# Row maxima kept on the chip's rows and picked by a constant, in an attention stage with another order of its steps

## The chip, the cores and the metric

The kernel runs on one core of one Trainium2 chip. The metric is the device time of one execution in microseconds; three runs gave 753.36, 757.16 and 757.61, so the median is 757.16. A profiled execution took 753.97 us.

## The reference

Two transformer layers on x of 4 sequences of 256 tokens with 256 features, float32. Each layer is `x = x + attn(layernorm(x))` and then `x = x + ffn(layernorm(x))`. The change touches attention alone:

```python
q = einsum(x, Wq) + bq          # 16 heads of 16 features
kg, vg = x @ Wk + bk, x @ Wv + bv   # 4 groups; 4 query heads share one
scores = einsum('bhqd,bhkd->bhqk', q, k) / sqrt(16)
scores = where(causal, -inf, scores)
attn = softmax(scores, axis=-1)
out = einsum('bhqk,bhkd->bhqd', attn, v)
```

Layer 1 also multiplies the result by `Wo` and adds `bo`. The feed-forward of layer 0 is a routed mixture of 8 experts with 2 shared ones, that of layer 1 one network with 8 low-rank experts.

## The kernel before

The program is written out by hand: each engine (PE for TensorE, DVE for VectorE, ACT for ScalarE, POOL for GpSimd, SP for the DMA queue) has its own list of instructions, which it runs in that order, and semaphores join the lists. `attention(l)` is PE's list of one layer, `attend(l)` DVE's, `stacked(l)` and `softmax(l)` ACT's, `causal_zeros(l)` POOL's, `maxima(sp, l)` SP's.

**Head.** `ln` norms x in two halves of four tiles: DVE takes moments, POOL raises to the power -0.5 (`rstd`, L388), DVE multiplies (`ln_norm`, L842). PE turns both halves (`features`), before the projections. `low` on POOL (L392) makes the low parts of weights.

**Ramp.** `qkv(l, h, i)` projects one of three outputs for one half h of the tokens; `qkv_high` on ACT and `qkv_low` on DVE split it into a high and a low part. `replicate` copies keys and queries into the layout of `KS` and `QS`, with PSUM banks by `REP_BANKS`; ACT's `replicated` brings each out. There are 26 (`REP`), 13 for each half.

**Loop.** A step n of eight treats two pairs `st` = 2n and 2n + 1 (sequence b = st // 4, group g = st % 4). Scores are computed twice. First with queries on the partitions, to find the maximum of each row: `scores_late` (queries 128 to 255) and `scores_early` (0 to 127), with three PSUM banks `A_BANKS` for units of two slots; DVE takes the maxima (`max_late`, `max_early`, L872). Once a sequence is through, `transposed_max(b)` turns `MX`, ACT's `neg_max` makes the negative (`nmh`, L591), DVE's `neg_low` its low part (`nml`, L891), and two DMAs of SP bring both to `NEGM` (L258, L260), rows 0 and 1 and rows 64 and 65, laid out head by head on one row. Then with keys on the partitions: `scores_all_queries` and `scores_late_queries`, with the three banks `B_BANKS`; a matmul of a constant of ones with `NEGM` adds the negative maximum (L1446, L1463). ACT takes exponentials (L611), POOL zeroes what is above the diagonal (L421, L431), `values` multiplies by the values (L1478, L1481), ACT brings that out (`values_out`, L626), `values_to_tokens` turns it (L1490), DVE's `finish` divides.

Heads lie in two row halves of 64 partitions (`rows_of`), which is why matmuls come in pairs, one for each slot. `max_taken` and `exp_taken` hold the second slot of a unit until the first slot of the unit before has been drained.

## Time and profile before

| | |
|---|---|
| median of three runs | 757.16 us |
| profiled execution | 753.97 us, span 752.2 us |
| PE busy | 654.4 us (87%) |
| DVE busy | 377.4 us (50%) |
| ACT busy | 271.8 us (36%) |
| POOL busy | 227.0 us (30%) |
| mean granted PE clock | 0.968 |
| attention of layer 0 | from about 11 to 108 us |
| attention of layer 1 | from about 397 to 495 us |

Busy shares are of the whole span; what a change in the attention is worth has to be read from its stretch. Rows of a timeline give the start, the duration, the engine, the line, the operation, its output and inputs, and in brackets the idle time of the engine before it with what ended it. Rows of the same line are merged, so a duration can cover several instructions (x7). Matmuls overlap, so the distance of two starts says more than a duration. A float32 matmul appears as two records.

### The profile page before, as it was taken

The numbers are of one execution on the slowest core, as the hardware profiler recorded it, in microseconds if no ns is written. First come the engines' busy times: TensorE is split into PE (matmuls) and PEld (weight loads), VectorE is DVE, ScalarE is ACT, GpSimd is POOL, SyncE is SP. The second block draws the span as 40 slices with busy tenths as digits, with TensorE's granted clock in tenths as the row PEclk, the third lists the DMA queues.
The fourth block names the chain that finished last, engine by engine and source line by source line (L and its number), as shares of the span: only waits on it lengthen the run. The fifth ranks groups of instructions, "written<-read, shape, count | busy, mean of one in ns | idle before, by whom it ended". The sixth has DMA issues, their size and how long they took to land.

```text
span 752.2 us, 10180 instructions
## 1 busy us (share of the span) xinstructions
PE 654.4 (87%) x3601; PEld 466.9 (62%) x3601; DVE 377.4 (50%) x821; ACT 271.8 (36%) x486; POOL 227.0 (30%) x252
## 2 busy tenths in 40 slices
PE   3989877999989999999937898867699999799994
PEld 2655535778756666666625555454478887588873
DVE  7555643753353333333236655466934446944444
ACT  3455554334311121212125365533543333233331
POOL 7023450167102212121242033323723231723210
PEclk9999999999999999999977999897999999999999
DMA  2000089573222121212140000012011212011200
GB/s 78 1 3 3 5 263 409 188 261 111 116 78 42 29 43 29 43 35 38 19 114 1 2 3 3 3 64 104 1 43 42 85 44 83 0 64 64 71 0 29
DMA packets 20881, 49.18 MB, mean 65 GB/s; under 512 B 2400, under 2 KB 13792, under 8 KB 20832
## 3 DMA queue, kind: packets, MB, share of 16 engines
q1 hardware_dynamic: 16752, 43.37, 16.9%
q0 software_dynamic: 4080, 5.15, 4.1%
q8 instruction: 31, 0.51, 0.3%
q14 instruction: 18, 0.15, 0.1%
HBM read 37.82 MB, written 10.43 MB: 64 GB/s over the span
## 4 chain that ended last, share of the span: by engine, by line
PE 74%; DVE 14%; ACT 6%; issue 2%; POOL 2%; DMA 1%; SPq 0%; DVEq 0%; POOLq 0%
PE PB L1634 11%; PE PB L1285 10%; PE PB L1287 10%; PE PB L1286 10%; PE PB L1684 7%; PE PB L1723 5%; PE PB L1642 3%; ACT P L611 2%; DVE XNP L842 2%; DVE MX L872 2%; PE PB L1677 2%; PE PB L1478 2%; PE PB L1364 2%; PE PB L1394 2%; PE PB L1444 1%
## 5 line engine op out<-in xcount | busy, mean ns | idle before, releaser
L392 POOL TENSOR_TENSOR W1L<-W1R,W1H 128x1024 fp32r<-128x1024 f32 (+1 forms) x28 | 52.0, 1859 | 109.7 <-ACT W1H L536 109.7
L872 DVE TENSOR_REDUCE MX<-PB 128x2 f32<-128x512 f32 (+1 forms) x96 | 61.8, 686 | 45.6 <-PE PB L1398 37.2
L1634 PE MATMUL PB<-WE,XGT 128*128 x184 | 82.9, 593 | 0.4 <-issue 0.4
L481 POOL DMA_INDIRECT total<-RY,out_row x23 | 36.0, 1567 | 154.0 <-DVE RY L1145 154.0
L611 ACT ACTIVATE P<-PB 128x512 f32<-128x512 f32 x96 | 52.3, 598 | 46.7 <-PE PB L1446 44.3
L706 ACT ACTIVATE RHT<-PB 128x512 f32<-128x512 f32 x23 | 13.7, 597 | 140.3 <-PE PB L1677 140.3
L1684 PE MATMUL PB<-WE,RHT 128*128 x230 | 55.7, 389 | 0.8 <-ACT RHT L706 0.8
L1233 DVE TENSOR_TENSOR XM<-SK,PB 128x512 f32<-128x512 f32 x28 | 19.2, 686 | 74.0 <-PE PB L1287 42.1
L421 POOL TENSOR_SCALAR_AFFINE_SELECT P<-P 128x256 f32<-128x256 f32 x64 | 26.2, 410 | 97.8 <-ACT P L611 95.4
L536 ACT ACTIVATE XKh<-XK 128x512 fp32r<-128x512 f32 x42 | 26.4, 632 | 78.0 <-DVE XK L1239 76.8
L1634 PEld LDWEIGHTS PB<-WE,XGT 128*128 128x128 f32 x184 | 33.3, 190 | 33.8 <-issue 33.7
L1684 PEld LDWEIGHTS PB<-WE,RHT 128*128 128x128 f32 x230 | 41.8, 190 | 12.5 <-issue 7.7
L1304 PE MATMUL PB<-ident,XNP 128*128 128x128 f32 x80 | 16.0, 367 | 36.4 <-DVE XNP L842 36.4
L1137 DVE COPY RHT<-PB 128x128 f32<-128x128 f32 x23 | 6.7, 292 | 63.4 <-PE PB L1677 63.4
L1304 PEld LDWEIGHTS PB<-ident,XNP 128*128 128x128 f32 x80 | 12.9, 191 | 38.8 <-DVE XNP L842 27.8
L828 DVE TENSOR_TENSOR XKl<-XK,XKh 128x512 fp32r<-128x512 f32 x42 | 29.6, 708 | 14.4 <-ACT XKh L536 13.9
L1285 PE MATMUL PB<-XKh,W1H 128*128 128x512 f32 x84 | 33.1, 394 | 1.6 <-DVE XKl L828 1.6
L1287 PE MATMUL PB<-XKl,W1H 128*128 128x512 f32 x84 | 32.8, 390 | 0.0
L1286 PE MATMUL PB<-XKh,W1L 128*128 128x512 f32 x84 | 32.7, 389 | 0.0
L392 POOL TENSOR_TENSOR WL<-WR,WH 128x768 fp32r<-128x768 f32 x10 | 18.7, 1871 | 46.2 <-ACT WH L536 46.2
L1285 PE MATMUL PB<-XTh,WH 128*128 128x512 f32 x80 | 31.8, 397 | 0.5 <-ACT counts L671 0.5
L1287 PE MATMUL PB<-XTl,WH 128*128 128x512 f32 x80 | 31.4, 392 | 0.0
(274 smaller groups left out, 1599.9 us busy)
## 6 DMA issues: line engine op xcount, KB each, us to landing
WE<-in_we SPq DMA_DIRECT2D x16, 960.0 KB, 7.5
W1R<-in_w SPq DMA_DIRECT2D x14, 768.0 KB, 4.4
WR<-in_w SPq DMA_DIRECT2D x10, 384.0 KB, 3.4
slots<-empty SPq DMA_DIRECT2D x1, 2990.0 KB, 11.6
XG<-slots SPq DMA_DIRECT2D x23, 130.0 KB, 2.1
X<-in_x SPq DMA_DIRECT2D x4, 256.0 KB, 3.9
total<-X SPq DMA_DIRECT2D x1, 1024.0 KB, 4.7
X<-total SPq DMA_DIRECT2D x4, 256.0 KB, 3.5
```

The source lines that it names most:

```text
L392: g.tensor_tensor(dst, src, f32(hi), ALU.subtract).then_inc(sem(then), 1)
L481: g.indirect_dma_start(out=total0, out_offset=bass.IndirectOffsetOnAxis(ap=out_row[:, i % 4:i % 4 + 1], axis=0), in_=RY[:, i % 2, :], in_o ...
L611: a.activation(dst(slot), src, ACT.Exp, scale=D ** -0.5).then_inc(sem("exp"), 1)
L828: v.tensor_tensor(dst, src, f32(hi), ALU.subtract).then_inc(sem(then), 1)
L872: v.tensor_reduce(out_(slot), bank_view(PB[A_BANKS[(2 * unit + slot) % 3]][:]), axis=AX.X, op=ALU.max)\
L1285: mm(out_, wh, xh, start=start, stop=False)
L1286: mm(out_, wl, xh, start=False, stop=False)
L1287: return mm(out_, wh, xl, start=False, stop=stop)
L1304: last = nc.tensor.transpose(bank(kt)[:, tsl(t)], XN[:, 4 * h + t, tsl(kt)], ident[:])
L1634: last = mm(PB[3 * (j % 2) + n][:], XGT[:, j % 2, kt, :], cols_of(ev, kt * WGU + n * 512, 512), start=kt == 0, stop=kt == KT - 1)
L1684: last = mm(PB[7][:, 128:128 + H], RHT[:, i % 2, k, :], cols_of(before, KT * WGU + k * H, H), start=k == 0, stop=k == IT0 - 1)
L1723: last = mm(PB[w][:], a_, b_[:, w, 1, et, :], start=False, stop=(et == ET - 1 and b_ is MAl), skip_group_check=True)
```

## The change

Negative maxima no longer go through DMAs. `MX` gets 32 columns, of which 16 are used, and `transposed_max` multiplies it four times with the identity, into four groups of 32 PSUM partitions. ACT writes the negative of all 128 rows to `NM`; DVE overwrites groups 1 and 3 with the low part. `HOT`, a constant that POOL builds in `head_rows` by one memset and four selects, has for each pair number one row of ones in each group, so a matmul `HOT` x `NM` adds the row of that head; it takes one matmul of 256 columns for each head in `scores_all_queries` and one of 128 in `scores_late_queries`. `NEGM`, `ones`, `nmh`, `nml` and their waits go, and with them SP's `maxima`. The low parts are counted by `nm_lo`, which PE now awaits.

The order of PE's list changes, in the ramp and in the loop, and the lists of ACT and DVE with it; `REP_IN_STEPS` says which replications stand where in a step. The second half's projections use banks 2, 3 and 1.

```diff
@@ -59,18 +59,21 @@
 NEG = -1e30
 A_BANKS = (4, 5, 6)
 B_BANKS = (7, 0, 1)
-QKV_BANKS = ((4, 5, 6), (7, 0, 1))
+QKV_BANKS = ((4, 5, 6), (2, 3, 1))
 QKV_ORDER = (2, 0, 1)
 REP = [(h, what, n) for h in range(NC)
        for what, n in [(w, m) for g in range(G) for w, m in (("K", g), ("Q", 2 * g), ("Q", 2 * g + 1))] + [("V", 0)]]
 NREP = len(REP) // NC
-REP_BANKS = (2, 3, 7, 0, 1, 2, 3, 7, 0, 1, 2, 3, 2,
-             3, 2, 3, 2, 3, 2, 3, 3, 3, 2, 2, 2, 3)
+REP_BANKS = (2, 3, 7, 0, 1, 2, 3, 7, 0, 1, 2, 3, 7,
+             2, 3, 2, 3, 2, 3, 3, 3, 3, 2, 2, 2, 3)
+REP_IN_STEPS = {(0, "late"): (13,), (0, "masked"): (14, 15), (0, "early"): (16, 17), (0, "end"): (18,),
+                (1, "late"): (19,), (1, "masked"): (20,), (1, "early"): (21,),
+                (2, "late"): (22,), (2, "masked"): (23,), (2, "early"): (24,), (3, "masked"): (25,)}
 N_SEL = 6
 UNITS = 3 * B * G // 2
-N_CONST = 8 + E
+N_CONST = 6 + E
 def two_layers(nc, x, wqkv0, bqkv0, wqkv1, bqkv1, wo, bo, wr, w0, we, a13, w1, out):
...
         bqkv = sb("bqkv", [128, 2, 3])
-        MX = sb("MX", [128, 2, 2, NH])
+        MX = sb("MX", [128, 2, 2, 32])
         rden = sb("rden", [128, 2, NH])
         logits = sb("logits", [128, NT, E])
         rt = [sb(f"rt{i}", [128, NT, E]) for i in range(4)]
...
@@ -143,7 +145,8 @@
         QS = at(32, "QS", [128, PAIRS, T], F32R)
         KS = at(0, "KS", [128, G, T], F32R)
-        NEGM = at(64, "NEGM", [128, 2, PAIRS, S], F32R)
+        NM = at(64, "NM", [128, 2, S], F32R)
+        HOT = at(68, "HOT", [128, PAIRS, 128], F32R)
         SEL = at(80, "SEL", [128, 2 * 2 * G * 128], F32R)
         SELQ = SEL[:, 0:2 * G * 128].rearrange("p (z n c) -> p z n c", z=2, n=G)
         SELK = SEL[:, 2 * G * 128:].rearrange("p (z n c) -> p z n c", z=2, n=G)
...
@@ -246,19 +247,6 @@
             return slice(t * 128, (t + 1) * 128)
-        def maxima(sp, l):
-            sp.wait_ge(sem("negm_zero"), l + 1)
-            for b in range(B):
-                sp.wait_ge(sem("nm_hi"), 4 * l + b + 1)
-                if b >= 2:
-                    for slot in range(2):
-                        sp.wait_ge(sem(f"b_mm{slot}"), UNITS * l + 6 * (b - 1))
-                sp.dma_start(f32(NEGM[0:65:64, b % 2, :, :]), f32(nmh[:])).then_inc(sem(f"negm{b % 2}"), 16)
-                sp.wait_ge(sem("nm_lo"), 4 * l + b + 1)
-                sp.dma_start(f32(NEGM[1:66:64, b % 2, :, :]), f32(nml[:])).then_inc(sem(f"negm{b % 2}"), 16)
         def ffn0_dmas(sp):
             def slices(a, z):
                 for it in range(a, z):
...
@@ -391,22 +376,22 @@
             def low(dst, src, hi, then):
                 g.tensor_tensor(dst, src, f32(hi), ALU.subtract).then_inc(sem(then), 1)
-            g.memset(f32(NEGM[:]), 0.0).then_inc(sem("negm_zero"), 1)
+            def head_rows(l):
+                g.memset(f32(HOT[:]), 0.0).then_inc(sem("hot"), 1)
+                for i, first in enumerate((0, 32, 72, 104)):
+                    pool.wait_ge(sem("hot"), 5 * l + i + 1)
+                    g.affine_select(out=HOT[:], in_=f32(HOT[:]), compare_op=ALU.not_equal, fill=1.0, base=-first,
+                                    pattern=[[-1, PAIRS], [0, 128]], channel_multiplier=1).then_inc(sem("hot"), 1)
             ln(0)
             pool.wait_ge(sem("wq_hi0"), 1)
             low(wql[:], wqr[:], wqh[:], "wq_lo0")
             g.memset(VAP[:], 1.0).then_inc(sem("va_ones"), 1)
-            g.memset(f32(ones[:]), 0.0).then_inc(sem("ones_zero"), 1)
-            pool.wait_ge(sem("ones_zero"), 1)
-            for s in range(2):
-                g.memset(f32(ones[64 * s:64 * s + 2, :]), 1.0).then_inc(sem("const"), 1)
-            pool.wait_ge(sem("const"), 8)
+            head_rows(0)
+            pool.wait_ge(sem("const"), 6)
             for e in range(E):
                 g.memset(iota[:, :, e:e + 1], float(e)).then_inc(sem("const"), 1)
-            def negm_zero():
-                g.memset(f32(NEGM[:]), 0.0).then_inc(sem("negm_zero"), 1)
             def causal_zeros(l):
                 def seen(unit):
...
@@ -585,20 +570,21 @@
             def neg_max(l, b):
                 act.wait_ge(sem("max_T"), 4 * l + b + 1)
-                if b:
-                    act.wait_ge(sem(f"negm{(b - 1) % 2}"), 64 * l + 32 * ((b - 1) // 2 + 1))
-                a.activation(nmh[:], PB[A_BANKS[2]][0:16, 0:S], ACT.Copy, scale=-1.0).then_inc(sem("nm_hi"), 1)
+                if b >= 2:
+                    for slot in range(2):
+                        act.wait_ge(sem(f"b_mm{slot}"), UNITS * l + 6 * (b - 1))
+                a.activation(NM[:, b % 2, :], PB[A_BANKS[2]][:, 0:S], ACT.Copy, scale=-1.0).then_inc(sem("nm_hi"), 1)
             def stacked(l):
                 for i in range(3):
                     qkv_high(l, 0, i)
-                replicated(l, 0, NREP)
-                for i in range(3):
+                replicated(l, range(NREP))
+                qkv_high(l, 1, 0)
+                neg_max(l, 0)
+                for i in range(1, 3):
                     qkv_high(l, 1, i)
-                neg_max(l, 0)
-                replicated(l, NREP, NREP + 3)
             def softmax(l):
                 def exponentials(unit, dst, j, users):
@@ -626,18 +612,17 @@
                     a.activation(OTS[:, n % 2, :], PB[2 + n % 2][:], ACT.Copy).then_inc(sem("ot_in"), 1)
                 for n in range(B * G // 2):
-                    r = NREP + 3 * (n + 1)
                     on_all_queries(2 * n)
-                    if r < len(REP):
-                        replicated(l, r, r + 1)
-                    on_late_queries(n)
+                    replicated(l, REP_IN_STEPS.get((n, "late"), ()))
                     if n:
                         values_out(n - 1)
-                    if r + 1 < len(REP):
-                        replicated(l, r + 1, r + 3)
+                    on_late_queries(n)
+                    for place in ("masked", "early"):
+                        replicated(l, REP_IN_STEPS.get((n, place), ()))
                     if n % 2 and (n + 1) // 2 < B:
                         neg_max(l, (n + 1) // 2)
                     on_all_queries(2 * n + 1)
+                    replicated(l, REP_IN_STEPS.get((n, "end"), ()))
                 values_out(B * G // 2 - 1)
             select(0)
...
@@ -886,10 +871,10 @@
                 def neg_low(b):
                     dve.wait_ge(sem("nm_hi"), 4 * l + b + 1)
-                    if b:
-                        dve.wait_ge(sem(f"negm{(b - 1) % 2}"), 64 * l + 32 * ((b - 1) // 2 + 1))
-                    v.scalar_tensor_tensor(out=nml[:], in0=PB[A_BANKS[2]][0:16, 0:S], scalar=-1.0, in1=f32(nmh[:]),
-                                           op0=ALU.mult, op1=ALU.subtract).then_inc(sem("nm_lo"), 1)
+                    for lows in (slice(32, 64), slice(96, 128)):
+                        v.scalar_tensor_tensor(out=NM[lows, b % 2, :], in0=PB[A_BANKS[2]][lows, 0:S], scalar=-1.0,
+                                               in1=f32(NM[lows, b % 2, :]), op0=ALU.mult, op1=ALU.subtract)\
+                         .then_inc(sem("nm_lo"), 1)
                 def finish(n):
...
                 max_early(1)
-                qkv_low(l, 1, 0)
                 neg_low(0)
-                qkv_low(l, 1, 1)
-                qkv_low(l, 1, 2)
+                for i in range(3):
+                    qkv_low(l, 1, i)
                 max_late(4)
                 for n in range(B * G // 2):
                     if 2 * n + 5 < B * G:
                         max_late(2 * n + 5)
                         max_early(n + 2)
+                    if n:
+                        finish(n - 1)
+                    if n % 2 and (n + 1) // 2 < B:
+                        neg_low((n + 1) // 2)
                     if 2 * n + 6 < B * G:
                         max_late(2 * n + 6)
-                    if n % 2 and (n + 1) // 2 < B:
-                        neg_low((n + 1) // 2)
                     if l and n >= 4:
                         for t in range(2 * (n - 4), 2 * (n - 4) + 2):
                             v.tensor_tensor(X[:, t, :], X[:, t, :], bob[:], ALU.add).then_inc(sem("x_bo"), 1)
-                    if n:
-                        finish(n - 1)
                     if l == 0 and n == 5:
                         dve.wait_ge(sem("x_att0"), 4)
...
-                    pe.wait_ge(sem("rep_act"), len(REP) * l + 8 + i)
+                    pe.wait_ge(sem("rep_act"), len(REP) * l + NREP - 1)
                 over_h(PB[QKV_BANKS[h][i]][:], lambda kt: wqh[:, kt, tsl(m)], lambda kt: wql[:, kt, tsl(m)], h)\
                     .then_inc(sem("qkv_mm"), 1)
-            def replicate(l, first, last_):
-                for n in range(first, last_):
+            def replicate(l, ns):
+                for n in ns:
                     h, what, k = REP[n]
                     bank = PB[REP_BANKS[n]]
                     before = [m for m in range(n) if REP_BANKS[m] == REP_BANKS[n]]
...
+                    if n == NREP:
+                        pe.wait_ge(sem("kvf"), 2 * l + 2)
                     if n == NREP + 9:
                         pe.wait_ge(sem("att"), 8 * l + 1)
...
@@ -1422,7 +1412,9 @@
                 def transposed_max(b):
                     pe.wait_ge(sem("max"), 48 * l + 12 * (b + 1))
                     for qt in range(2):
-                        last = nc.tensor.transpose(PB[A_BANKS[2]][0:16, tsl(qt)], MX[:, b % 2, qt, :], ident[:])
+                        for i in range(4):
+                            last = mm(PB[A_BANKS[2]][32 * i:32 * i + 32, tsl(qt)], MX[:, b % 2, qt, :], ident[:],
+                                      start=True, stop=True)
                     last.then_inc(sem("max_T"), 1)
                 def banks_for_exp(unit):
@@ -1438,13 +1430,16 @@
                     unit, b, g = 3 * (st // 2) + 2 * (st % 2), st // G, st % G
                     q, banks = b * S, banks_for_exp(unit)
                     if g == 0:
-                        pe.wait_ge(sem(f"negm{b % 2}"), 64 * l + 32 * (b // 2 + 1))
+                        pe.wait_ge(sem("nm_lo"), 2 * (4 * l + b + 1))
                     for slot, r in enumerate(rows_of):
                         exp_taken(unit, slot)
                         mm(banks[slot][:], KS[r, g, q:q + 128], QS[r, 2 * g:2 * g + 2, q:q + S], start=True, stop=False)
-                    for slot, r in enumerate(rows_of):
-                        mm(banks[slot][:], ones[r, :], NEGM[r, b % 2, 2 * g:2 * g + 2, :], start=False, stop=True)\
-                            .then_inc(sem(f"b_mm{slot}"), 1)
+                    for j in range(2):
+                        for slot, r in enumerate(rows_of):
+                            last = mm(banks[slot][:, j * S:(j + 1) * S], HOT[r, 2 * g + j, :], NM[r, b % 2, :],
+                                      start=False, stop=(j == 1))
+                            if j:
+                                last.then_inc(sem(f"b_mm{slot}"), 1)
                 def scores_late_queries(n):
...
-                    for slot, r in enumerate(rows_of):
-                        mm(banks[slot][:], ones[r, :], NEGM[r, b % 2, p:p + 4, 128:256], start=False, stop=True)\
-                            .then_inc(sem(f"b_mm{slot}"), 1)
+                    for i in range(4):
+                        for slot, r in enumerate(rows_of):
+                            last = mm(banks[slot][:, tsl(i)], HOT[r, p + i, :], NM[r, b % 2, 128:256],
+                                      start=False, stop=(i == 3))
+                            if i == 3:
+                                last.then_inc(sem(f"b_mm{slot}"), 1)
                 def values(st):
@@ -1471,7 +1469,7 @@
                         pe.wait_ge(sem("att"), 8 * l + n - 1)
                     if g % 2 == 0 and n < 4:
-                        pe.wait_ge(sem("rep_act"), len(REP) * l + (19, 22, 25, 26)[n])
+                        pe.wait_ge(sem("rep_act"), len(REP) * l + (18, 22, 25, 26)[n])
                     pe.wait_ge(sem("zeroed"), 48 * l + 6 * n + (6 if st % 2 else 4))
                     q0 = (g % 2) * S
                     for i in range(4):
...
@@ -1494,48 +1492,47 @@
                 features(l)
                 for i in range(3):
                     qkv(l, 0, i)
-                replicate(l, 0, 6)
+                replicate(l, range(6))
                 pe.wait_ge(sem("const"), N_CONST)
                 pe.wait_ge(sem("qkv_lo"), 6 * l + 3)
                 pe.wait_ge(sem("kvf"), 2 * l + 1)
                 scores_late(0)
-                replicate(l, 6, 9)
+                replicate(l, range(6, 9))
                 scores_late(1)
+                replicate(l, range(9, 12))
                 scores_early(0)
-                replicate(l, 9, 12)
                 scores_late(2)
+                replicate(l, (12,))
                 scores_late(3)
                 scores_early(1)
-                replicate(l, 12, NREP)
-                for i in range(3):
-                    qkv(l, 1, i)
+                qkv(l, 1, 0)
+                transposed_max(0)
+                qkv(l, 1, 1)
                 scores_late(4)
-                transposed_max(0)
-                replicate(l, NREP, NREP + 3)
-                pe.wait_ge(sem("qkv_lo"), 6 * l + 6)
-                pe.wait_ge(sem("kvf"), 2 * l + 2)
+                qkv(l, 1, 2)
+                pe.wait_ge(sem("hot"), 5 * (l + 1))
                 for n in range(B * G // 2):
-                    r = NREP + 3 * (n + 1)
+                    scores_all_queries(2 * n)
                     if 2 * n + 5 < B * G:
                         scores_late(2 * n + 5)
-                        scores_early(n + 2)
-                    scores_all_queries(2 * n)
-                    if r < len(REP):
-                        replicate(l, r, r + 1)
-                    scores_late_queries(n)
+                    replicate(l, REP_IN_STEPS.get((n, "late"), ()))
                     if n:
                         values(2 * n - 1)
-                    if r + 1 < len(REP):
-                        replicate(l, r + 1, r + 2)
+                    if n == 0:
+                        pe.wait_ge(sem("qkv_lo"), 6 * l + 6)
+                    scores_late_queries(n)
+                    replicate(l, REP_IN_STEPS.get((n, "masked"), ()))
+                    if 2 * n + 5 < B * G:
+                        scores_early(n + 2)
+                    replicate(l, REP_IN_STEPS.get((n, "early"), ()))
+                    if n:
+                        values_to_tokens(n - 1)
+                    scores_all_queries(2 * n + 1)
+                    if n % 2 and (n + 1) // 2 < B:
+                        transposed_max((n + 1) // 2)
                     if 2 * n + 6 < B * G:
                         scores_late(2 * n + 6)
-                    if r + 1 < len(REP):
-                        replicate(l, r + 2, r + 3)
-                    if n % 2 and (n + 1) // 2 < B:
-                        transposed_max((n + 1) // 2)
-                    scores_all_queries(2 * n + 1)
-                    if n:
-                        values_to_tokens(n - 1)
+                    replicate(l, REP_IN_STEPS.get((n, "end"), ()))
                     values(2 * n)
                 values(B * G - 1)
                 values_to_tokens(B * G // 2 - 1)
```

## Rows read from the trace of the kernel before

**Rows 1.** Stretch table, loop: span, busy PE PEld DVE ACT POOL, clock, DMA share, GB/s.

```profile
45.50:94.80 49.30, 42.85 (x453) 25.35 (x448) 28.45 (x54) 27.55 (x54) 17.17 (x36) 1.00 0.03 9
```

**Rows 2.** Waits of TensorE, 36 to 110 us: total us, times, longest us.

```profile
PE PB L1413 <- DVE MX L872: 4.1, 6, 0.7
...
PE PB L1459 <- ACT P L611: 2.3, 4, 0.6
```

**Rows 3.** Timeline of TensorE, one step: start us, us, line, operation [idle before].

```profile
80.44 0.58 PE L1444 MATMUL PB<-QS,KS 64*128 64x512 f32 x1
...
84.08 0.40 PE L1446 MATMUL PB<-NEGM,ones 64*128 64x512 f32 x2
84.41 0.66 PE L1490 MATMUL PB<-ident,OTS 128*128 128x128 f32 x4
84.99 0.63 PE L1478 MATMUL PB<-P,VAP 128*17 128x256 f32 x8
85.44 0.40 PE L1481 MATMUL PB<-P,VAP 128*17 128x128 f32 x8
85.77 0.50 PE L1394 MATMUL PB<-KS,QS 64*128 64x256 f32 x4
86.11 0.39 PE L1398 MATMUL PB<-causal,rotated 64*128 64x256 bf16 x4
86.26 0.30 PE L1413 MATMUL PB<-KS,QS 64*128 64x128 f32 x1
87.28 0.66 PE L1413 MATMUL PB<-KS,QS 64*128 64x128 f32 x7 [0.72 <-DVE MX L872]
87.68 0.60 PE L1417 MATMUL PB<-causal,rotated 64*128 64x512 bf16 x3
...
88.04 0.58 PE L1444 MATMUL PB<-QS,KS 64*128 64x512 f32 x1
```

**Rows 4.** Timeline around batch 3 of layer 0.

```profile
90.87 0.39 PE L1425 MATMUL PB<-ident,MX 128*16 128x128 f32 x2
...
94.81 0.50 PE L1444 MATMUL PB<-QS,KS 64*128 64x512 f32 x2 [1.52 <-DMA NEGM<-nml]
```

**Rows 5.** Groups by line: xcount | busy, mean ns | idle before.

```profile
L872 DVE TENSOR_REDUCE MX<-PB 128x2 f32<-128x512 f32 x64 | 41.2, 685 | 37.7 <-PE PB L1398 37.2
...
L611 ACT ACTIVATE P<-PB 128x512 f32<-128x512 f32 x96 | 52.3, 598 | 46.7 <-PE PB L1446 44.3
...
L431 POOL TENSOR_SCALAR_AFFINE_SELECT P<-P 128x512 f32<-128x512 f32 x32 | 19.6, 638 | 7.6 <-ACT P L611 7.6
...
L1446 PEld LDWEIGHTS PB<-NEGM,ones 64*128 64x128 f32 x64 | 7.6, 196 | 0.0
```

**Rows 6.** Stretch table where the granted clock falls.

```profile
96.00:102.00 6.00, 5.78 (x50) 2.98 (x50) 1.11 (x3) 3.45 (x8) 3.71 (x7) 0.72 1.08 341
474.00:486.00 12.00, 10.86 (x93) 5.53 (x91) 3.97 (x10) 6.58 (x13) 4.38 (x10) 0.72 0.01 3
```

**Rows 7.** Timeline of the ramp, layer 0.

```profile
42.27 0.47 PE L1364 MATMUL PB<-stgh,SEL 128*128 128x512 f32 x1 [1.19 <-DVE stgl L862]
...
50.47 0.63 PE L1478 MATMUL PB<-P,VAP 128*17 128x256 f32 x8
```

**Rows 8.** Timeline of the norming, both layers.

```profile
4.41 3.50 POOL L394 MEMSET NEGM<- 128x4096 f32 x1
...
9.27 5.42 DVE L842 TENSOR_SCALAR XNP<-X,meanvar,rstd 128x256 f32<-128x256 f32 x8 [1.00 <-POOL rstd L388]
...
14.75 1.97 PE L1304 MATMUL PB<-ident,XNP 128*128 128x128 f32 x8 [2.01 <-DVE XNP L842]
...
398.78 1.31 POOL L392 TENSOR_TENSOR wol<-wor,woh 128x512 fp32r<-128x512 f32 x1
...
398.89 1.35 DVE L842 TENSOR_SCALAR XNP<-X,meanvar,rstd 128x256 f32<-128x256 f32 x1
```

**Rows 9.** Timeline of GpSimd at the start of layer 1.

```profile
393.49 0.24 POOL L385 TENSOR_SCALAR vareps<-meanvar 128x4 f32<-128x4 f32 x1 [2.93 <-DVE meanvar L837]
```

16 lines of the change are left out of this document (7 added, 9 removed).

## The prediction

> **What bounds the kernel now.** I read the change first as places in the program. It touches both attention stages and the ten microseconds ahead of them, so I took the stretch table of the pair loop of layer 0 [rows 1]: in 49.3 us the matrix engine (PE) is busy 42.9 us, VectorE 28.5, ScalarE 27.6, GpSimd 17.2. PE is the engine that the loop runs at, and what can be won is the 6.5 us in which it stands, plus what the busy figure hides. The view of waits names the stops [rows 2]: six on the row maxima (L1413 after L872) and four on ScalarE's exponentials (L1459 after L611). The timeline shows their true length. In the step from 80.44 to 88.04 us [rows 3] the first matmul of `scores_early` goes at 86.26 and the seven others only at 87.28, where the next would have come 0.08 later: 0.94 us lost, a quarter more than the 0.72 noted at the row, since the weight loads start over too. ScalarE's stop is 0.57 in the list, so about 0.75. The 7.60 us step then holds 5.9 us of work. Last, before batch 3, `scores_all_queries` at 94.81 stands 1.52 us on the small DMA [rows 4].
>
> **Why the stops are there.** Three PSUM banks serve two-bank units, so the second slot of a unit needs the first slot of the unit before to be drained: one VectorE maximum of 0.69 us or one ScalarE pass of 0.60 us [rows 5], plus the hand-over. In the old order `scores_late(2n+5)` stands directly before `scores_early(n+2)`, and from n = 4 on (no replication left) `scores_all_queries(2n)` directly before `scores_late_queries(n)`. The new order puts `values` between them.
>
> **The sum, both layers together.**
>
> 1. *Maxima, n = 1 to 5.* Ten stops of 0.94: -9.4 us. What covers them now: after `scores_late(2n+5)` PE has `values` (0.78: 84.99 to 85.77) and `scores_late_queries` (twice the 0.33 of step 5) before `scores_early`; VectorE needs 0.7 of it.
>
> 2. *Exponentials.* At n = 4, 5 `scores_late` and `values` (1.3 us) stand between; four stops of 0.75 go: -3.0. At n = 6, 7 there are no maxima left and the order only exchanges waits: `values(2n)` must now wait for two passes of ScalarE behind `scores_late_queries` (1.2) and the last GpSimd select (0.64) [rows 5], 2.1 us with the hand-overs, covered by `values_to_tokens` (0.58: 84.41 to 84.99) and one `scores_all_queries` (0.66). I give nothing there, and -0.9 is lost: +0.9.
>
> 3. *DMA.* Layer 0: -1.6. In layer 1 it does not show, because the clock was down (step 6).
>
> 4. *New waits.* `transposed_max` moves forward, before `scores_late(2n+6)`, and queues behind max_early. Behind it: ScalarE's copy, then two VectorE operations which stand after `finish`, all of 256 columns and about 0.4 each (an estimate from 0.60 and 0.69 for 512), before `scores_all_queries(2n+2)` may start. I walk: PE has `scores_late(2n+6)` and `values(2n)` to cover about 1.5 us; left over 0.4 us for batches 1 and 2, 1.05 us for batch 3, where there is no `scores_late` left: 2 x 1.85 = +3.7.
>
> 5. *More instructions.* The constant picks a row per head. For all queries it is four matmuls of 256 columns for two of 512; L1394 is that shape and takes 0.34 us for four (85.77 to 86.11), the old pair 0.33 (84.08 to 84.41): nothing. For late queries eight of 128 columns: L1413 issues seven in 0.40 (87.28 to 87.68), so 0.46 against 0.33, +0.13 a step. The maxima are turned by eight fp32 matmuls with 32 columns of weights, where two transposes took 0.39 [rows 4]; L1481, fp32 and 128 columns in column groups, takes 0.33 for eight records (85.44 to 85.77), and each fp32 matmul counts as two: 0.66, +0.3 a batch. In the loop up to n = 5: 2 x (5 x 0.13 + 3 x 0.3) = +3.1. ScalarE's copy is 128 rows instead of 16 at the same width; same time. The memset of `MX` (128 columns, VectorE) falls where VectorE waits for x.
>
> 6. *Clock.* In 96 to 102 us and 474 to 486 us the granted clock means 0.72, it falls to 1.2 GHz in the middle [rows 6]: 0.28 x 6 + 0.28 x 12 = 5.1 us of PE time. Both come late in the loop, after the steps with two stops each. With fewer stops it should fall less, but the new tail has stops too. Ends 0 and 5.1; I take 3.0: -3.0.
>
> 7. *Ramp.* The old one stands 1.19 us at 42.27 behind VectorE's `qkv_low` and reaches `values(0)` at 50.47 [rows 7]. New, walked with the same durations: the second slot of early(0) waits no more (three replications between), late(2), V, late(3), early(1) are paced by VectorE's pairs of 1.38 and end near 33.7; first projection to 35.1; turned maxima to 35.8, other projections and late(4) to 39.1, first `scores_all_queries` at 39.1, ahead of that old stop, one stop of 0.9 on late(5), because max_late(4) now queues behind three `qkv_low`. `values(0)` ends at 47.7 instead of 51.2. -3.5 each: -7.0. In layer 1 ScalarE's table load comes behind the last projection and delays the first exponential; PE has late(5) and a replication before it asks for it.
>
> 8. *Start of layer 0.* The 3.50 us memset of `NEGM` held GpSimd until 7.91, and VectorE idled 1.00 us for rstd: norming can start 1.0 earlier, at 8.3. But GpSimd then builds `HOT` while VectorE norms the second half. A VectorE `tensor_scalar` that meets a long GpSimd instruction waits for its end: at 398.89 one took 1.35 us instead of 0.40, until `wol` was done at 400.09 [rows 8], and only one operation passed between two of GpSimd's. `HOT` is a memset of 1024 columns (0.9 by the 3.50 for 4096) and four selects; 638 ns for 512 columns [rows 5] gives between 0.64 and 1.28 us each; I take 1.09, with 0.14 between. `wql` from 9.6, by `wol`'s 1.31 for 512 columns 1.9 us for 768, VAP and `HOT` to 12.9, and one norming after it and after each of three selects: last at 16.7, where PE's transposes start at 14.75 before. +2.0. Lower end: all four slip through behind the memset, -0.7. The Trainium skill, "SBUF — State Buffer", "Who interferes with whom", says that a VectorE operation in a two-port mode and a GpSimd instruction exclude each other for a whole instruction; the trace agrees at 398.89.
>
> 9. *Start of layer 1.* GpSimd's work grows from the memset to 0.9 + 4 x 1.23 = 5.8 us, +2.3 by the 3.50 of layer 0; it stood 2.93 us idle before the variances came [rows 9]. Nothing; if that cover were gone, PE would start later by the excess.
>
> 10. *SP.* Its queue no longer holds the maxima DMAs, so the slot fill and the first shared weights go out before the attention ends; no wait for them is among PE's. Zero, possibly a small gain.
>
> Sum: -9.4 - 3.0 + 0.9 - 1.6 + 3.7 + 3.1 - 3.0 - 7.0 + 2.0 = **-14.3 us**. The profiled run took 753.97 us (span 752.2), 3.2 below the median of the three, 757.16, and 0.6 above the lowest. 753.97 - 14.3 = 739.7; from the median it would be 742.9. I say **740 us**.
>
> **Rivals.** (A) *Everything goes better* (0.14): the clock stays up (-2.1 more), norming slips through (-2.7), and the walked waits of step 4 vanish (-3.7): about 731. For it: PE is nearly gapless. Against: VectorE has 4.1 us of maxima and about 1.2 of `finish` in a new step of 6.0, and 0.8 more where neg_low joins.
> (B) *The waits for maxima move instead of vanishing* (0.14): VectorE serves max_early, `finish`, neg_low, late(2n+6) in order, and `finish` itself waits for `values_to_tokens`; if each late(2n+5) stands 0.9 on it, ten stops return, +9.4: about 749 to 752. For it: those 6.1 us together. Against: rows 3, where VectorE's three pairs take 4.1 of 7.6 us.
> (C) *The weight loads of the picks don't hide* (0.06): 80 more matmuls a layer; at the 196 ns of a 64x128 load [rows 5] each, 160 x 0.19 = +30, of which 2 were charged: about 766. It is slower than before from 0.1 us per added matmul on. Against: L1413 issues one every 0.057 us.
> (D) *The new ramp gives nothing* (0.10), because ScalarE, doing replications and exponentials in order, stretches it: +7, 747.
>
> The Trainium skill, "TensorEngine Tiling (Array Packing)", "Key Properties", says that a change of tiling mode drains PE. By it, column groups for the maxima put a drain on each side; the transposes of 16 columns are followed by the next matmul within the 0.39 us of their row, so the sum would stay within 0.1 us a batch.
>
> **Numbers.** Forecast 0.56, own range 735 to 745. With A to D the range for 8 in 10 is 730 to 751. A measurement of this kernel can tell about 1%, 7.6 us, from no change: faster than 749.6 is the forecast, A, D and a third of B, less a little for what I have not seen: 0.83; same 0.11; slower 0.06, C.
>
> **What would show it.** Steps 1, 2: L1413 and L1459 leave the list of waits for n up to 5, and the step near n = 4 is about 6.0 us. Step 3: no DMA in PE's waits. Step 4: `scores_all_queries` of batch 3 waits about 1 us on VectorE. Step 5: eight picks in 0.46 us. Step 7: first exponential near 39.9, before the 42.27 of the old stop. Step 8: the last XNP of the first norming ends at 16.7. It is wrong if the step stays above 7 us, if picks are spaced like their weight loads, or if the clock stays at 1.2 GHz for longer than before.

## The result and the profile after

The changed kernel takes **750.56 us** (median of 9, 749.14 to 753.07) against 757.03 us (median of 9, 753.36 to 758.62) for the kernel before: ratio **0.9931**, 95% interval 0.991 to 0.9953. It is faster by 6.5 us in the medians, by 0.7%, where 1.9% was forecast. That is outside the 735 to 745 us of the forecast, inside the wide range of 730 to 751, and less than the 1% from which on the prediction would have called it faster (749.6 us). The profiled execution took 750.13 us (span 748.4, mean granted clock 0.964) against 753.97 (752.2, 0.968), so the two traces that are set against each other below lie only 3.8 us apart: -3.8 where the sum said -14.3.

I read first where the two traces drift apart, at the same instruction in each (start in us; `values(0)` is its first matmul, the turn back the last `values_to_tokens`):

| point | before | changed | change in this stretch |
|---|---|---|---|
| second block of transposes, layer 0 | 14.75 | 16.36 | +1.6 |
| first replication | 21.52 | 23.86 | +0.7 |
| `values(0)` | 50.47 | 52.52 | -0.3 |
| last turn back | 108.01 | 105.65 | -4.4 |
| first block of transposes, layer 1 | 396.85 | 397.49 | +3.0 |
| first replication | 407.49 | 409.31 | +1.2 |
| `values(0)` | 436.52 | 437.96 | -0.4 |
| last turn back | 494.42 | 489.70 | -6.2 |
| end of the span | 752.2 | 748.4 | +0.9 |

The two loops together became 10.6 us shorter. Everything outside loops and ramps went the wrong way, and the ramps gave almost nothing. How much of these rows is the clock of single executions, and not the change, shows only with `before_fill` below.

**The loop.** The waits of TensorE (PE) from 36 to 110 us, changed kernel (total us, times, longest):

```profile
...
PE PB L1476 <- POOL P L416: 2.4, 2, 1.7
PE PB L1384 <- DVE MX L857: 1.4, 1, 1.4
PE PB L1436 <- DVE NM L875: 0.8, 1, 0.8
PE PB L1488 <- ACT OTS L612: 0.7, 1, 0.7
PE PB L1403 <- DVE MX L857: 0.5, 1, 0.5
```

(The row left out, 2.7 us, is a wait behind the attention that both kernels have.) The six stops of [rows 2] on the maxima before `scores_early` (L1413 there, L1403 here) are gone: the one that is left stands at 36.00 us, in the ramp, and had its like before. The four on the exponentials are none, and no DMA is left. New are the waits on GpSimd's selects (L1476) at the end of the loop, 1.74 us at 97.95 and 0.65 at 103.13. A step of the same place as [rows 3], timeline of the changed kernel:

```profile
78.53 0.50 PE L1436 MATMUL PB<-QS,KS 64*128 64x512 f32 x2
78.86 0.40 PE L1439 MATMUL PB<-NM,HOT 64*128 64x256 f32 x4
79.10 0.65 PE L1384 MATMUL PB<-KS,QS 64*128 64x256 f32 x4
...
81.03 0.56 PE L1459 MATMUL PB<-NM,HOT 64*128 64x128 f32 x8
81.42 0.61 PE L1403 MATMUL PB<-KS,QS 64*128 64x128 f32 x8
...
84.91 0.50 PE L1436 MATMUL PB<-QS,KS 64*128 64x512 f32 x2
```

It has no idle time in brackets and takes 6.38 us (78.53 to 84.91) instead of 7.60. In 45 to 90 us PE is busy 44.56 us; before it was 40.07. Batch 3 stops on VectorE's low halves as foreseen, but for 0.77 us:

```profile
92.44 0.50 PE L1436 MATMUL PB<-QS,KS 64*128 64x512 f32 x2 [0.77 <-DVE NM L875]
```

**The start.** Three answers on the norming of layer 0 (timelines of GpSimd, VectorE and PE, changed kernel):

```profile
9.27 1.80 POOL L377 TENSOR_TENSOR wql<-wqr,wqh 128x768 fp32r<-128x768 f32 x1
...
12.60 4.80 POOL L384 TENSOR_SCALAR_AFFINE_SELECT HOT<-HOT 128x1024 fp32r<-128x1024 f32 x4
```

```profile
7.68 1.35 DVE L827 TENSOR_SCALAR XNP<-X,meanvar,rstd 128x256 f32<-128x256 f32 x4
9.32 6.99 DVE L827 TENSOR_SCALAR XNP<-X,meanvar,rstd 128x256 f32<-128x256 f32 x4 [0.29 <-POOL rstd L373]
```

```profile
16.36 1.97 PE L1291 MATMUL PB<-ident,XNP 128*128 128x128 f32 x8 [5.24 <-DVE XNP L827]
17.99 0.78 PE L1272 MATMUL PB<-XTh,wqh 128*128 128x512 f32 x1
18.56 0.63 PE L1273 MATMUL PB<-XTh,wql 128*128 128x512 f32 x1
18.99 0.63 PE L1274 MATMUL PB<-XTl,wqh 128*128 128x512 f32 x1
```

The same four norming operations take 1.35 us for the first half of the tokens and 6.99 for the second, beside `wql` and `HOT`. Behind it PE has stood 5.24 us, and its next matmuls start 0.43 us apart (18.56 to 18.99), against 0.23 four microseconds later: half speed. The kernel before has this half speed too, after 2.01 us without work [rows 8], only for less long.

**The ramp.** Timelines of PE, ScalarE and VectorE, changed kernel:

```profile
43.62 0.28 PE L1384 MATMUL PB<-KS,QS 64*128 64x256 f32 x1
45.28 0.50 PE L1384 MATMUL PB<-KS,QS 64*128 64x256 f32 x3 [1.38 <-DVE MX L857]
```

```profile
43.16 0.69 ACT L553 ACTIVATE stgh<-PB,bqkv 128x512 fp32r<-128x512 f32 x1 [1.57 <-PE PB L1274]
```

```profile
43.88 0.75 DVE L847 SCALAR_TENSOR_TENSOR stgl<-PB,bqkv,stgh 128x512 fp32r<-128x512 f32 x1 [1.15 <-ACT stgh L553]
44.55 2.69 DVE L857 TENSOR_REDUCE MX<-PB 128x2 f32<-128x512 f32 x4
```

The stop of 1.38 us at 45.28 is in `scores_late(5)`, which needs a bank that max_late(4) drains. On VectorE that maximum stands behind the last projection's low half, this one behind ScalarE's high half, and this one behind PE's projection, which the new order puts after `scores_late(4)`. VectorE is idle 1.15 us while the drained bank is what PE waits for.

**The clock.** Stretch tables (span, busy PE, PEld, DVE, ACT, POOL, granted clock, DMA share, GB/s), changed kernel and then the kernel before:

```profile
96.00:102.00 6.00, 4.20 (x60) 2.74 (x59) 0.87 (x3) 3.56 (x7) 3.57 (x9) 1.00 0.01 3
108.00:116.00 8.00, 6.15 (x23) 4.14 (x23) 4.78 (x15) 0.03 (x1) 3.45 (x4) 0.79 1.00 417
386.00:408.00 22.00, 8.39 (x29) 6.99 (x30) 13.63 (x31) 6.92 (x13) 12.53 (x13) 0.53 0.29 87
474.00:486.00 12.00, 10.40 (x144) 7.10 (x144) 5.87 (x13) 7.87 (x16) 6.08 (x13) 1.00 0.01 1
...
214.00:220.00 6.00, 4.56 (x8) 2.02 (x9) 1.96 (x8) 0.00 (x0) 0.00 (x0) 0.72 0.61 197
```

```profile
108.00:116.00 8.00, 5.32 (x29) 3.96 (x30) 5.78 (x17) 2.40 (x4) 5.04 (x4) 1.00 0.78 288
216.00:222.00 6.00, 5.36 (x19) 2.90 (x19) 1.46 (x7) 0.64 (x2) 0.00 (x0) 1.00 0.61 197
```

The two low stretches of [rows 6] are gone, all 5.1 us of lost clock (length times one minus the clock). Two others have come outside the loops, at 110 and 216 us, 1.7 us each, and the one at the start of layer 1 is longer by as much again. So up to 480 us both traces lose the same, 13.7 us. Over the whole span the clock lost is 23.9 us before and 27.2 after; the 3.3 us more lie behind 480 us, nearly all in the last stage, which is 0.9 us longer.

### The profile page after: what moved, and what is told of

It reads as the page before. It is cut to its first block, busy times and chain, and to the rows that moved or that the text cites. A ratio compares the mean times of both kernels' runs of the same rounds, so it can differ in the third digit from the quotient of the medians.

```text
span 748.4 us, 10718 instructions
## 1 busy us (share of the span) xinstructions
PE 659.7 (88%) x3873; PEld 478.1 (64%) x3873; DVE 386.5 (52%) x830; ACT 273.4 (37%) x486; POOL 229.9 (31%) x257
## 3 DMA queue, kind: packets, MB, share of 16 engines
q1 hardware_dynamic: 16464, 43.11, 16.7%
## 4 chain that ended last, share of the span: by engine, by line
PE 77%; DVE 14%; ACT 3%; issue 2%; DMA 2%; POOL 1%; SPq 0%; DVEq 0%
PE PB L1272 11%; PE PB L1631 11%; PE PB L1274 10%; PE PB L1273 10%; PE PB L1681 7%; PE PB L1720 5%; PE PB L1639 3%; DVE XNP L827 2%; PE PB L1354 2%; PE PB L1476 2%; PE PB L1674 2%; PE PB L1384 2%; PE PB L1355 1%; PE PB L1436 1%; DVE MX L857 1%
## 5 line engine op out<-in xcount | busy, mean ns | idle before, releaser
L1631 PE MATMUL PB<-WE,XGT 128*128 x184 | 84.6, 603 | 0.4 <-issue 0.4
L691 ACT ACTIVATE RHT<-PB 128x512 f32<-128x512 f32 x23 | 13.7, 597 | 142.0 <-PE PB L1674 142.0
L1220 DVE TENSOR_TENSOR XM<-SK,PB 128x512 f32<-128x512 f32 x28 | 19.2, 687 | 74.1 <-PE PB L1274 42.1
## 6 DMA issues: line engine op xcount, KB each, us to landing
slots<-empty SPq DMA_DIRECT2D x1, 2990.0 KB, 11.8
```

The lines of the kernel that those rows point to most:

```text
L1631: last = mm(PB[3 * (j % 2) + n][:], XGT[:, j % 2, kt, :], cols_of(ev, kt * WGU + n * 512, 512), start=kt == 0, stop=kt == KT - 1)
```

## Experiments

All medians are of 5 to 12 runs; ratios are against the kernel before on the same chip. `after_again` is the changed kernel itself beside the first three:

> The changed kernel itself, beside the next three on one chip, so that they can be set against it. Both theories: 750 to 751 us, ratio 0.991 to 0.995. Its spread is the error of every comparison below.

Measured: 750.25 us, 0.9923 (0.9895 to 0.9952).

### The two halves of the change, one at a time

`rows_only`: the kernel before with `NM`, `HOT` and the picks, every list of work in the old order.

```diff
-    for slot, r in enumerate(rows_of):
-        mm(banks[slot][:], ones[r, :], NEGM[r, b % 2, 2 * g:2 * g + 2, :], start=False, stop=True)
+    for j in range(2):
+        for slot, r in enumerate(rows_of):
+            last = mm(banks[slot][:, j * S:(j + 1) * S], HOT[r, 2 * g + j, :], NM[r, b % 2, :],
+                      start=False, stop=(j == 1))
```

> The kernel before with the new rows alone (NM and HOT instead of NEGM, ones and the 16 small transfers), every engine in the old order. Theory A (the two parts of the change add up: the rows take the stops for the transfers away, and the new order of the steps gives the rest): the waits of TensorE on a DMA before all(4), all(8), all(12) are gone, about -9.4 us for both layers by rows 2 of before, but the picks cost some 3 us, HOT costs 2.3 us at the start, and a new wait on VectorE's low halves takes 1 to 2 us per batch back because the old order has the maxima just ahead of all(2n): 752 to 755 us. Theory B (the rows do it all, the order is worth nothing): 750 to 751 us, the time of the changed kernel.

Measured: **767.53 us, ratio 1.0168** (1.0119 to 1.0218). Neither theory: the rows alone make the kernel 11.6 us slower. In its profiled execution 5.1 us more clock is lost than in that of the kernel before. Its waits of PE, 36 to 115 us:

```profile
PE PB L1400 <- DVE MX L856: 4.7, 7, 0.8
PE PB L1451 <- ACT P L595: 2.3, 4, 0.6
```

The stops on maxima and exponentials are all there: only the order removes them. My expectation had written the -9.4 down to the transfers, which was a slip: [rows 2] has them on VectorE, and the transfers showed in one stop [rows 4]. Against the kernel before, at the points of the table above: first replication +2.6, ramp +1.0 (0.4 of it a longer stop behind `qkv_low`, 1.62 us for 1.19), loop of layer 0 +0.5, up to the transposes of layer 1 +3.0, first replication there +1.3, ramp +3.6 (the clock means 0.66 in 436 to 446 us), loop +0.5, rest +0.6. A step shows what the picks cost, timeline of `rows_only`:

```profile
57.41 0.50 PE L1436 MATMUL PB<-NM,HOT 64*128 64x256 f32 x4
57.85 0.50 PE L1351 MATMUL PB<-stgh,SEL 128*128 128x512 f32 x1
...
62.23 0.64 PE L1413 MATMUL PB<-ident,MX 128*32 128x128 f32 x16
62.80 0.50 PE L1433 MATMUL PB<-QS,KS 64*128 64x512 f32 x2
```

Four picks of 256 columns take 0.44 us where the old pair took 0.42 at the same place; turned maxima take 0.57 instead of 0.31. The eight picks of 128 columns take 0.49 instead of 0.32. In the new order the same picks take 0.24 and 0.39 us (78.86 to 79.10 and 81.03 to 81.42 above).

`order_only`: the changed kernel with the old rows and transfers.

```diff
-    pe.wait_ge(sem("nm_lo"), 2 * (4 * l + b + 1))
+    pe.wait_ge(sem(f"negm{b % 2}"), 64 * l + 32 * (b // 2 + 1))
...
+    for slot, r in enumerate(rows_of):
+        mm(banks[slot][:], ones[r, :], NEGM[r, b % 2, 2 * g:2 * g + 2, :], start=False, stop=True)\
+            .then_inc(sem(f"b_mm{slot}"), 1)
```

> The changed kernel with the old rows (NEGM, ones, the 16 small transfers, 16-row transposes, picks of 512 columns) and every engine in the new order. Theory A (the order gives the gain and the rows only clear its way): the picks and turned maxima cost 0.17 us a step and 0.26 us a batch less, about -2 us a layer, and HOT's 1.6 us at the start are saved, but the transfer, which now has only late(2n+6) and values(2n) in front of it, holds all(4), all(8), all(12) for 2 to 3 us each, +6 to +9 us a layer: 757 to 765 us. Theory B (the transfers are hidden with either order, but for batch 3): 744 to 748 us, faster than both.

Measured: **752.17 us, 0.9935** (0.9906 to 0.9963). Waits of PE, 36 to 110 us, `order_only`:

```profile
PE PB L1443 <- DMA NEGM<-nml: 5.8, 3, 2.6
```

The mechanism of A holds (three stops of up to 2.6 us in layer 0, 5.5 us together in layer 1), but its time does not: stops of 5.8 and 5.5 us, and 1.7 us of lost clock in each loop, still leave the loops 1.7 and 3.1 us shorter than before, and the start is cheaper without `HOT` (first replication 21.25 instead of 23.86). So **the order carries the gain and the rows alone lose**. With the new order the rows are worth 2.7 and 3.1 us in the loops (55.9 and 54.8 us against 53.1 and 51.7), where `order_only` has a fall of the clock in each and the changed kernel none, minus what `HOT` costs at the start and 0.7 us in each ramp. In the whole that is nothing: the spans of the two profiled executions are 748.5 and 748.4 us, and the intervals of the two ratios overlap.

### The ramp

`old_ramp`: the changed kernel with the old order up to the loop; banks and lists to match.

```diff
-                qkv(l, 1, 0)
-                transposed_max(0)
-                qkv(l, 1, 1)
-                scores_late(4)
-                qkv(l, 1, 2)
+                replicate(l, (12,))
+                for i in range(3):
+                    qkv(l, 1, i)
+                scores_late(4)
+                transposed_max(0)
+                replicate(l, range(NREP, NREP + 3))
```

> The changed kernel with the old ramp (13 replications, three projections of the second half, late(4), turned maxima, three more replications ahead of the loop) and the new order inside the loop. Theory A (the shorter ramp gave nearly nothing, as the replications only moved into step 0 and late(5) stops 1.4 us behind VectorE): values(0) of layer 0 at 52 to 53.5 us as in the changed kernel (52.5), the time 750 to 752 us. Theory B (the ramp did give the 3.5 us per layer that was forecast, and something else took it back): values(0) near 56 us, the time 755 to 757 us.

Measured: 756.47 us, 0.999 (0.9962 to 1.0018), twelve runs from 748.94 to 758.44. The time says B, the trace says A: from the first replication to `values(0)` it takes 28.8 and 29.7 us in the two layers, against 28.66 and 28.65 in the changed kernel. The new ramp is worth 0.2 and 1.1 us. The rest of the median goes with the clock: the run of 748.94 had 0.968, six of the seven above 755 had 0.950 to 0.953. Why this order loses more clock I have not settled.

`max4_first`: only VectorE's list is changed.

```diff
-                for i in range(3):
-                    qkv_low(l, 1, i)
+                qkv_low(l, 1, 0)
+                qkv_low(l, 1, 1)
                 max_late(4)
+                qkv_low(l, 1, 2)
```

> The changed kernel with VectorE's max_late(4) moved ahead of its last projection low (between 41.99 and 43.88 us, where it stood idle for 1.15 us). Theory A (late(5) stops for 1.4 us per layer because max_late(4) stands behind a low half that waits for ScalarE): the stop at 43.6 us is gone or under 0.2 us, values(0) comes 1.2 to 1.5 us earlier in each layer, the time 747.5 to 748.5 us. Theory B (another wait takes its place: ScalarE's exponentials of all(0) or the replication's banks are as late): values(0) moves by less than 0.4 us, the time 750 to 751 us.

Timelines of VectorE and PE, `max4_first`:

```profile
43.86 1.28 DVE L857 TENSOR_REDUCE MX<-PB 128x2 f32<-128x512 f32 x2
45.09 0.75 DVE L847 SCALAR_TENSOR_TENSOR stgl<-PB,bqkv,stgh 128x512 fp32r<-128x512 f32 x1
```

```profile
44.83 0.40 PE L1385 MATMUL PB<-KS,QS 64*128 64x256 f32 x4
```

The stop is gone, and the ramp takes 26.9 and 27.9 us: 1.8 and 0.8 less, where A said 1.2 to 1.5 in each layer. In layer 1 a stop takes its place that B had named: `scores_late_queries` now waits for the first exponential, in front of which ScalarE loads a table (timelines of PE and ScalarE, `max4_first`):

```profile
432.75 0.50 PE L1455 MATMUL PB<-QS,KS 64*128 64x256 f32 x3 [0.58 <-ACT P L597]
```

```profile
430.81 1.28 ACT L597 ACT_TABLE_LOAD   x1
```

The median, 750.23 us (0.9909, 0.9877 to 0.9941), does not show it: in the profiled run a fall of the clock at 98 to 102 us made the loop of layer 0 1.4 us longer. In the combination below the ramp is as short, and there the time shows it.

### The start of a layer

`hot_late`: `HOT` is filled behind the projection's low halves.

```diff
-            head_rows(0)
...
+            pool.wait_ge(sem("qkv_lo"), 3)
+            head_rows(0)
```

> The changed kernel with HOT built later: in both layers GpSimd fills it only after the third low half of the first projection, and the first picks need it 20 us after that. Theory A (HOT holds VectorE's norming of the second half: four selects of 1.2 us with one norming operation let through between two): the second block of transposes starts 3.5 to 4.5 us earlier (12 to 13 us instead of 16.2), the first replication of layer 0 with it (19.5 to 20.5 instead of 23.9); layer 1 stays as it is; the time 746 to 747.5 us. Theory B (the weight low half wql holds the norming and HOT only follows it): the transposes move by under 1 us, the time 749 to 751 us.

Measured: 748.06 us, 0.9876 (0.9853 to 0.9898). From PE's first transposes to the first replication 11.7 us instead of 14.7 (without the 3.50 us memset of `NEGM` the first transposes come at 9.0 to 10.2 us, by when x arrives). The second half of the norming still takes 4.16 us: `wql` holds it too.

`norm_free`: `wql`, and in layer 1 `wol`, wait as well.

```diff
             ln(0)
+            pool.wait_ge(sem("xn"), 8)
             pool.wait_ge(sem("wq_hi0"), 1)
             low(wql[:], wqr[:], wqh[:], "wq_lo0")
```

> As the run before, and in both layers GpSimd also computes the low half of the projection weights (wql, in layer 1 wol behind it) only after the eighth norming. Theory A (any long GpSimd instruction stops the norming): in layer 0 the second half of the norming takes 1.4 us as the first does (9.3 to 10.7), the first replication is near 18 us, 6 us earlier; in layer 1 the second half takes 1.4 instead of 3.8 us and the replication comes 2.4 us earlier; the time 742 to 744 us. Theory B (PE then waits for wql instead, 1.8 us on GpSimd): 1 to 2 us of it come back in each layer, the time 745 to 747 us.

Timeline of VectorE, `norm_free`:

```profile
8.63 1.35 DVE L831 TENSOR_SCALAR XNP<-X,meanvar,rstd 128x256 f32<-128x256 f32 x4
10.27 1.38 DVE L831 TENSOR_SCALAR XNP<-X,meanvar,rstd 128x256 f32<-128x256 f32 x4 [0.29 <-POOL rstd L373]
```

1.38 us instead of 6.99, PE never waits for `wql`, and the first replication comes 7.8 us after the first transposes. Theory A holds here and in layer 1 (1.38 instead of 3.81). The Trainium skill, "SBUF — State Buffer", "Who interferes with whom", says that of a GpSimd instruction and a VectorE one in a two-port mode the first to issue holds the shared ports for its whole length, and that issue order decides who blocks. By that rule it is enough to let GpSimd's work issue later, and the trace agrees at 10.27. The time, 746.62 us (0.9872, 0.9829 to 0.9914), is 2.6 us above A's range and in B's: PE does not wait for `wql`, but in 400 to 440 us of the profiled run

```profile
400.00:440.00 40.00, 37.45 (x235) 24.17 (x237) 19.35 (x31) 19.42 (x35) 8.90 (x13) 0.79 0.00 1
```

the clock means 0.79, and the ramp of layer 1 takes 36.2 us instead of 28.65.

`combo`: `norm_free`, `max4_first`, and GpSimd's two operations for the second norm of layer 0 behind its selects of P1 in step 6.

```diff
-                    if l == 0 and n == 6:
-                        ln(1, (0,))
                     on_all_queries(2 * n)
...
+                    if l == 0 and n == 6:
+                        ln(1, (0,))
                     on_all_queries(2 * n + 1)
```

> As the run before, with max_late(4) ahead of VectorE's last projection low, and with GpSimd's two operations for the second norm of layer 0 behind its selects of P1 in step 6 instead of ahead of all of step 6. Expected if the parts add: values(12) of layer 0 stops 0.7 instead of 1.7 us, the ramp of each layer is 0.8 to 1.5 us shorter, 2.5 to 3.5 us in all against the run before: 739 to 742 us. If the clock takes it back, as it seems to have done in the run with max_late(4) alone (a fall of 1.7 us of lost clock at 98 to 102 us): 742 to 745 us.

Measured: **737.36 us, 0.9742** (0.9716 to 0.9768), 20 us below the kernel before and 13 below the changed one, and better than the 739 to 742 us expected. `values(12)` now stops 0.65 us instead of 1.74:

```profile
90.20 0.63 PE L1480 MATMUL PB<-P,VAP 128*17 128x256 f32 x8 [0.65 <-POOL P L413]
```

Against the changed kernel: first replication 5.0 us earlier, ramp 1.7 shorter, the stretch to layer 1 2.5 shorter (the falls at 110 and 216 us are not in it, though its waits ahead of the router are not filled), start of layer 1 4.0 shorter and its ramp 0.7; the last stage is 1.1 longer. The loop of layer 0 is only 0.4 shorter, as a new stop of 0.64 us on GpSimd comes at 92.34.

`combo_all_norms`: the same wait at the third norming that has long GpSimd work beside it, the last stage's.

```diff
             ln(3)
+            pool.wait_ge(sem("xn"), 32)
             pool.wait_ge(sem("ab_hi"), 1)
```

> The combination with one wait more: in the last stage, too, GpSimd starts its long low halves (ABl, 1.8 us, and two of W1L, 3.6 us together) only after VectorE's last norming. Theory A (the rule found at the start of both layers holds at the third place, where the second half of the norming takes 5.95 us instead of 1.35): the second block of transposes of the last stage comes 4 to 4.6 us earlier (6.2 us after the first one now, then 1.8), 1 us of which may come back where the down-projections' factors are built 1.4 us later: 733 to 735 us. Theory B (PE then waits for ABl instead, or the clock falls more often): 736 to 738 us.

Timelines of VectorE, first `combo`, then `combo_all_norms`:

```profile
489.10 5.85 DVE L830 TENSOR_SCALAR XNP<-X,meanvar,rstd 128x256 f32<-128x256 f32 x4 [0.29 <-POOL rstd L373]
```

```profile
493.22 1.39 DVE L831 TENSOR_SCALAR XNP<-X,meanvar,rstd 128x256 f32<-128x256 f32 x4 [0.29 <-POOL rstd L373]
```

The last stage is 3.5 us shorter (256.3 us behind the last turn back instead of 259.7), yet the median is 737.14 us (0.9732, 0.9702 to 0.9762). In the profiled run the clock fell at 100 to 106, at 206 to 212 and at 408 to 416 us, where it had not in `combo`, and the last turn back came 4.1 us later. So the norming is free at the third place too, and the median shows nothing of it.

### The clock

Here matmuls whose result nobody reads (bf16, 512 columns) keep PE busy where it would stand. `fill_l1`: 27 in the 12 us ahead of layer 1's norming and 5 between its two blocks of transposes, 8.5 us in all.

```diff
+    pe.wait_ge(sem("y"), NTILE)
+    filler(3)
+    for name, count in (("va_ones", 2), ("hot", 6), ("hot", 7), ("hot", 8), ("hot", 9), ("hot", 10),
+                        ("ln_stats", 20), ("ln_rstd", 5)):
+        pe.wait_ge(sem(name), count)
+        filler(3)
...
+        if l and h == 0:
+            filler(5)
```

> The changed kernel with 32 matmuls more whose result nobody reads (bf16, 512 columns, into a bank that is free), in groups of three to five over the 12 us in which PE waits for the rows and the norming of layer 1; nothing else is changed. Theory A (the clock falls because PE stands, and what comes then is paid at half speed): the granted clock stays at 1.0 from 386 to 408 us, the eight transposes take 1.1 instead of 2.0 us and the first matmuls of the projection go every 0.23 instead of 0.43 us; the first replication of layer 1 comes 2.5 to 3.5 us earlier after the transposes' start, the time 747 to 748 us. Theory B (the clock falls for another reason, or comes back at the same place): same clock, time 750 to 752 us.

Stretch table and timeline of PE, `fill_l1`:

```profile
386.00:408.00 22.00, 15.17 (x69) 7.96 (x68) 15.01 (x32) 7.97 (x15) 13.04 (x13) 1.00 0.31 90
```

```profile
401.81 1.09 PE L1291 MATMUL PB<-ident,XNP 128*128 128x128 f32 x8 [1.92 <-DVE XNP L827]
...
403.36 0.40 PE L1273 MATMUL PB<-XTh,wql 128*128 128x512 f32 x1
403.59 0.40 PE L1274 MATMUL PB<-XTl,wqh 128*128 128x512 f32 x1
```

The clock is 1.00 where it was 0.53, the matmuls go every 0.23 us, and the first replication comes 9.55 instead of 11.8 us after the transposes. The Trainium skill, "TensorE: Matmul & The Clock Gate", "Part 1: The HAM clock gate (the "warmup" mystery)", says that the low clock is what an idle PE gets and activity releases it; the trace agrees here, 1.00 with the fillers and 0.53 without. The whole gains nothing: 750.30 us (0.9915, 0.9889 to 0.994). Of the 2 us still ahead at the last turn back (487.71), 0.3 are left at the end of the span.

`fill_router`: 8 and 5 of them in the two waits (2.7 and 1.7 us) ahead of the router of layer 0.

```diff
             def router(l, c):
+                if l == 0:
+                    filler(5 if c else 8, c)
```

> The changed kernel with 13 matmuls more whose result nobody reads (bf16, 512 columns, 1.7 and 1.1 us), put into PE's two waits of 2.7 and 1.7 us ahead of the router of layer 0. Theory A (the fall of the clock at 110 to 114 us comes from these waits): no low clock between 104 and 120 us, the first expert matmuls of layer 0 come 1.2 us earlier, the time 749 us. Theory B (the fall comes from something before it, or from chance): the clock falls there as before in the profiled run, the time 750 to 751 us.

Measured: 747.89 us, 0.9879 (0.9852 to 0.9907), the six runs within 1.5 us. Stretch tables, `fill_router`:

```profile
108.00:116.00 8.00, 6.86 (x35) 4.24 (x33) 5.17 (x15) 0.99 (x3) 3.85 (x4) 1.00 0.96 393
214.00:220.00 6.00, 5.31 (x19) 2.90 (x19) 1.50 (x7) 0.59 (x2) 0.00 (x0) 1.00 0.63 199
```

The fall at 110 us is gone, and with it the one at 216 us, 100 us behind the fillers, which no theory had foretold. The stretch to layer 1 takes 289.6 us instead of 291.8, so 2.3 of the +3.0 of the table go with these two falls. But the waits alone do not make them: the kernel before has the same two (2.67 and 1.67 us) at a clock of 1.00, and `combo` and `combo_fill` too. Of the 17 traces ten have both falls, 105.8 to 105.9 us apart, and seven have neither; in all 17, falls or not, PE stands 1.64 or 1.65 us ahead of the place of the second.

`before_fill` and `rows_fill`: the same 13 matmuls in the kernel before and in `rows_only`. `combo_fill`: 40 of them ahead of layer 1's norming, in `combo`. `best_fill`: both sets in `combo_all_norms`.

```diff
+    pe.wait_ge(sem("y"), NTILE)
+    filler(5)
+    for name, count, n in (("va_ones", 2, 14), ("x_in0", 32, 6), ("ln_stats", 20, 5), ("ln_rstd", 5, 5),
+                           ("ln_stats", 24, 5)):
+        pe.wait_ge(sem(name), count)
+        filler(n)
```

> The kernel before with the 13 unread matmuls in PE's two waits ahead of the router of layer 0, and nothing of the change. The kernel before comes out at two levels, 753.5 to 754.6 us with a mean granted clock of 0.968 to 0.971, and 755.8 to 759.3 us with 0.960 to 0.965. Theory A (the upper level is the executions in which the clock falls around the router of layer 0): only the lower level is left, 752.5 to 754.5 us in every run, clock 0.968 or more, so 1.7 to 2.5 us of what the change gained is lost by chance after it and not by the change. Theory B (the two levels come from another place): the runs spread from 753 to 759 us as before.

Measured: 755.07 us, 0.9989 (0.9973 to 1.0006), runs from 753.82 to 757.43. Theory A falls: the upper level is not this place alone. The profiled run has no low clock before 384 us and still ends at 754.0, with 6.8 us of clock lost at 504 to 519.

But for the 13 matmuls this is the kernel before, so the two traces also say how far one program differs from itself. Its half speed at the start lasts longer (timeline of PE, `before_fill`; the kernel before is back at 0.23 us from start to start by 18.54):

```profile
19.91 0.63 PE L1287 MATMUL PB<-XTl,wqh 128*128 128x512 f32 x1
20.34 0.49 PE L1285 MATMUL PB<-XTh,wqh 128*128 128x512 f32 x1
```

From the second transposes to the first replication it takes 7.8 us (the kernel before 6.8, the changed one 7.5), at the start of layer 1 12.0 (10.6, 11.8), in the last stage 260.8 (257.8, 258.7): the +0.7, +1.2 and +0.9 of the table are no more than one program's own spread. Its ramps take 28.9 and 28.9 us, as before. Its loops, with no fall of the clock in them, take 56.2 and 56.3 us instead of 57.5 and 57.9. So of the 10.6 us that the loops gave, 3.0 are clock and 7.6 are work.

> The new rows with the old order everywhere, and the 13 unread matmuls. Without them 767.5 us. Theory A (3 us of the 11 that it stood above the kernel before came from the falls of the clock at 116 to 122 and 222 to 228 us): these are gone, 764 to 765 us. Theory B (the picks and the turned maxima cost all of it): 767 us.

Measured: 766.69 us, 1.0156 (1.0119 to 1.0193), 10.4 us above its base instead of 11.6, a difference that the intervals do not resolve (the two falls are gone, another of 3.4 us at 104 to 112 is new): theory B, with the start, the ramps and the clock of layer 1 (3.4 us lost at 436 to 444 again) as the parts.

> The combination (HOT and wql after the norming, max_late(4) earlier, the norm's two operations later) with 40 unread matmuls in the wait of 13 us ahead of layer 1's norming. Theory A (the clock stays up there and what is won stays): the first replication of layer 1 comes 7.0 us after the transposes' start or less instead of 7.9, and the time is 735 to 737 us. Theory B (the fall is only put off, as in the run with the fillers alone, where 2 us were won at 407 us and lost again in the last stage): 737 to 739 us.

Measured: 737.38 us, 0.9745 (0.9716 to 0.9774). No low clock from 376 to 392 us any more, but one at 406 to 410; the ramp of layer 1 takes 29.5 us instead of 28.0. Theory B.

> The combination with all three normings free of GpSimd's long operations, plus both sets of unread matmuls (before the router of layer 0, and in the wait ahead of layer 1's norming). Without them 737.1 us, in whose trace the clock fell at 100 to 106 and 206 to 212 us (1.7 us of lost clock each), at 380 to 392 (5.1) and 408 to 416 us (3.4). Theory A (a stop of PE costs twice, as time and as a fall of the clock after it, and unread matmuls take the second price away): no low clock before 480 us, 731 to 734 us. Theory B (the falls move elsewhere and take back what is won): 736 to 738 us.

Measured: **733.10 us, 0.9686** (0.9659 to 0.9713), the fastest. The profiled run lost 16.7 us of clock, 3.4 of them before 480 us (406 to 414). Theory A but for that one fall. It is 17 us below the changed kernel.

## Why the prediction missed

The direction was right and the size was not: -3.8 us between the profiled executions, -6.5 in the medians, where the sum said -14.3. By its own steps:

- **Steps 1 and 2, the order in the loop: held.** The ten plus four stops are gone. At n = 6, 7 the new waits on GpSimd come to 3.9 us in both layers, against 2.3 on the exponentials there before: 1.6 more where 0.9 was charged. `rows_only` against the changed kernel, which differ in the order, gives 4.9 and 6.7 us in the loops, 1.7 of the latter clock, for the forecast 5.75 a layer. The step is 6.38, not 6.0 us: I summed blocks from their own durations, and the first matmul of a block is followed by the next after 0.33 us where the others take 0.23 (37.04, 37.37 and 37.60 us).
- **Step 3, DMA: held**, and larger than its price: with the new order the transfers would have stopped PE 5.8 and 5.5 us in the two layers (`order_only`).
- **Step 4, new waits: oversized.** 0.77 us at batch 3 and none at batches 1 and 2, where 3.7 were charged for both layers.
- **Step 5, more instructions: about right** in the loop (0.17 for 0.13 a step, 0.26 for 0.3 a batch, 256 columns 0.02 for nothing). What I did not cost is the ramp: `rows_only` is 1.0 us longer there.
- **Step 6, the clock: right inside the loops, nothing outside.** The falls inside the loops are gone, 5.1 us of lost clock, and against `before_fill` that gave 3.0 us of time, as forecast. I priced none elsewhere. Two new ones behind the attention cost up to 3.0 us (`fill_router` takes 2.3 back). That they are there in the trace after and not in the one before is not explained by the waits, which both have.
- **Step 7, the ramp: the largest miss.** -7.0 forecast, -0.7 measured. The walk gave late(5) a stop of 0.9 us behind three `qkv_low`; it is 1.4, and max_late(4) waits not for VectorE's work but for ScalarE's, which waits for the projection that the order had moved back. `max4_first` gives 1.8 and 0.8 us of it back with one line. Measured from the first replication, the first `scores_all_queries` starts 1.6 us later than the walk had it (19.2 for 17.6), where blocks were again summed from their own durations. These are 2.1 of the 3.2 us that layer 0 fell short of the walk; the rest is not located. The first exponential came at 43.86, not near 39.9. The table load in layer 1, which I had seen coming, showed only once VectorE's stop was gone.
- **Step 8, the start of layer 0: held.** +1.6 at the transposes for +2.0, the last norming done at 16.31 for 16.7. But I took the cost of `HOT` as the question, when `wql` before it already held the norming, in both kernels. The 0.7 us behind it is a longer half speed, and `before_fill` has more of it without `HOT`.
- **Step 9: held.** `HOT` in layer 1 ends 0.4 us before the variances, as forecast. PE's wait there is 0.15 us longer; the 1.2 us of longer half speed is within one program's spread. **Step 10: nothing**, as said.

Added up, the loops without their clock gave 7.6 us for the 6.3 of steps 1 to 5, and the clock in them the 3.0 of step 6. Of the 10.5 us between -14.3 and -3.8, step 7 is 6.3. The stretch behind the attention, the start of layer 1 and the last stage are 5.1, and nothing there is shown to come from the change. The loops took 1.3 back.

Of the rivals, B gave the nearest time (749 to 752) but did not happen: the stops on the maxima went. That its range holds the result is luck. D (the ramp gives nothing, 747) is what happened to step 7, for another reason than it gave: VectorE's list, not ScalarE's load, held PE. C did not happen: eight picks issue in 0.39 to 0.49 us, not in eight times 0.196.

What stays open: why the falls at 110 and 216 us come together, and in some traces and not in others, and why single runs of the same kernel lie up to 11 us apart with the clock (746.60 to 757.56 for `fill_l1`). `before_fill` shows that no one place explains it.

## What to carry to other kernels

Test the halves of a change apart: here one alone costs 10 to 12 us and the other carries the gain, and the whole looks like a small success. When an in-order queue stalls, look at what stands behind the stalled instruction (max_late(4)) and at what GpSimd does beside it (the norming), not only at the instruction that is late. A stop of the matrix engine can cost twice, its time and the half speed that may follow; but before such a row of a table is put down to the change, compare two traces of one program, as here 10.6 and 12.0 us for the same stretch.

## What the runs showed of the hardware

- Four VectorE operations of 128x256 took 1.35 to 1.39 us alone, and 3.81, 4.16, 5.85 and 6.99 us beside long GpSimd instructions, at three places of the program. A GpSimd select of 128x1024 took 1.2 us.
- Matmuls that nobody reads, 1.7 and 1.1 us of them, removed a fall of the clock that followed directly and one 100 us later; the median went from 750.6 us (0.9931) to 747.9 (0.9879). In other traces both falls were missing with the same waits unfilled. 32 such matmuls, 8.5 us in all, kept the clock at 1.00 over 22 us in which it had been 0.53.
- The mean granted clock of twelve runs of one kernel (`old_ramp`) lay between 0.950 and 0.968, and the times between 758 and 749 us. Two traces of the kernel before, one of them with the 13 matmuls at the router, took 10.6 and 12.0 us for the start of layer 1.
- A load of ScalarE's table took 1.28 us, and where VectorE no longer held PE it cost PE a stop of 0.58 us.
- Sixteen matmul records with 32 columns of weights (eight fp32 matmuls, four to a row of column groups) took 0.57 us, where two transposes of 16 columns took 0.31.
